# A gated block of layer norm, 8-bit matmul and routed LoRA on one core: four row tiles share the context load, and context codes are made from bytes inside f16 elements

**Trace summary.** The page is one execution under the profiler, slowest core; times in us unless marked ns, Lnnn a source line. Parts: engine busy times, 40 slices in busy tenths (PEclk is TensorE's granted clock), DMA queues, the critical chain, the costliest instruction groups (busy, mean ns, idle before and its releaser), DMA issues. The chain is left out here.

```text
span 421.7 us, 7130 instructions
## 1 busy us (share of the span) xinstructions
PE 355.9 (84%) x2352; PEld 207.1 (49%) x2352; DVE 314.9 (75%) x732; ACT 260.8 (62%) x240; POOL 85.6 (20%) x74
## 2 busy tenths in 40 slices
PE   0075569489898999989898999999999999999974
PEld 0032324265545454645555565656565656565552
DVE  2469994889877878787878777777777777676684
ACT  1757796578868585868777465656555565656150
POOL 1000000222222040403122222222313231314030
PEclk9999759779999999999999999999999999999986
DMA  4999980269474645465552322222322222312022
GB/s 143 331 400 426 427 371 2 99 209 307 185 234 133 210 145 189 181 184 173 195 203 101 100 103 101 99 99 99 99 99 99 99 99 99 102 50 101 0 101 100
DMA packets 22240, 68.51 MB, mean 162 GB/s; under 512 B 3204, under 2 KB 3716, under 8 KB 20100
## 3 DMA queue, kind: packets, MB, share of 16 engines
q1 hardware_dynamic: 22216, 68.20, 45.3%
HBM read 51.42 MB, written 16.78 MB: 162 GB/s over the span
## 5 line engine op out<-in xcount | busy, mean ns | idle before, releaser
L538 PE MATMUL ps_main<-q,q1T 128*128 128x512 f16 x928 | 212.1, 379 | 0.0
L538 PEld LDWEIGHTS ps_main<-q,q1T 128*128 128x128 f16 x928 | 87.7, 98 | 101.0 <-issue 7.0
L404 ACT ACTIVATE h_hi<-x,small_tile 128x1024 f16<-128x1024 f32 x32 | 39.4, 1233 | 61.6 <-DVE small_tile L825 61.6
L350 POOL TENSOR_TENSOR h_lo<-work,h_hi 128x1024 f16<-128x1024 f32 x31 | 66.7, 2151 | 46.1 <-ACT work L408 44.3
L809 DVE SCALAR_TENSOR_TENSOR x<-ps_main,small_tile,xt 128x512 f32<-128x512 f32 x60 | 44.7, 746 | 24.2 <-DMA out_x<-x 14.8
L787 DVE BATCH_NORM_STATS2 small_tile<-xt 128x6 f32<-128x512 f32 x64 | 40.7, 682 | 19.8 <-DMA xt<-in_x 19.8
L344 POOL TENSOR_TENSOR small_tile<-small_tile 128x1 f32<-128x1 f32 x16 | 8.8, 551 | 200.8 <-DVE small_tile L821 200.8
L390 ACT ACTIVATE x_byte<-xt,small_tile 128x1024 uint8<-128x1024 f32 x32 | 38.1, 1233 | 16.2 <-DVE small_tile L803 16.2
L814 DVE BATCH_NORM_STATS2 small_tile<-x 128x6 f32<-128x512 f32 x64 | 44.3, 692 | 1.7
L883 DVE TENSOR_TENSOR x<-ps_delta,x 128x512 f32<-128x512 f32 x64 | 42.3, 683 | 2.7 <-PE ps_delta L604 2.7
L383 ACT ACTIVATE ctx_stage<-ctx_stage,small_tile 128x1024 uint8<-128x1024 f32 x32 | 38.7, 1233 | 3.4 <-DMA ctx_stage<-in_ctx 3.4
(11 more groups left out here) (97 smaller groups left out, 367.8 us busy)
## 6 DMA issues: line engine op xcount, KB each, us to landing
xt<-in_x SPq DMA_DIRECT2D x32, 512.0 KB, 3.8
q<-in_ctx SPq DMA_DIRECT2D x16, 1024.0 KB, 18.0
ctx_stage<-in_ctx SPq DMA_DIRECT2D x32, 512.0 KB, 5.4
out_x<-x SPq DMA_DIRECT2D x64, 256.0 KB, 2.2
x<-in_L_ffn_A SPq DMA_DIRECT2D x1, 512.0 KB
x<-in_L_ffn_B SPq DMA_DIRECT2D x1, 512.0 KB, 14.9
small_tile<-in_L_xattn_x_scale SPq DMA_DIRECT2D x2, 0.5 KB, 4.0
small_tile<-in_L_xattn_x_zp SPq DMA_DIRECT2D x2, 0.5 KB, 4.3
```

The costliest lines, as they stand in the source:

```text
L350: nc.gpsimd.tensor_tensor(h_lo[:, h, :], work[:, h, :], h_hi[:, h, :], ALU.subtract).then_inc(h_lo_ready, 1)
L404: nc.scalar.activation(h_hi[:, h, :], x1[:, b % 2, half(h)], ACT.Identity, bias=h_bias[:, :], scale=h_rstd[:, :]).then_inc(h_hi_ready, 1)
L538: mm = pe.matmul(acc[:, :], q1T[:, b % 2, k, :], q2[:, batch(b), k, cols(n)], start=(k == 0), stop=(k == KT - 1))
```

**Timings so far.**

| what | value |
|---|---|
| median of 3 runs | 423.47 us (422.93 to 424.0) |
| the profiled execution's own time | 423.39 us |
| its span | 421.7 us |
| mean granted TensorE clock | 0.958 |
| TensorE busy | 355.9 us (84%) |
| VectorE busy | 314.9 us (75%) |
| ScalarE busy | 260.8 us (62%) |
| GpSimd busy | 85.6 us (20%) |
| DMA | 68.51 MB, mean 162 GB/s |

**Reference program.**

```python
def fake_quant(x, s, z):
    q = clip(round(x / s + z), 0, 255)
    return (q - z) * s

def lora(h, A, B, Wr):                    # h: rows x 2048
    logits = h @ Wr.T                     # rows x 4
    gates = softmax(keep_top_2(logits))
    mid = einsum('tf,erf->ter', h, A)
    return sum_e(gates * einsum('ter,eor->teo', mid, B) * 4.0)

x = x + tanh(g_xattn) * (fake_quant(layernorm(x), s1, z1) @ fake_quant(ctx, s2, z2))
x = x + tanh(g_ffn) * lora(layernorm(x), A, B, Wr)
```

**Change tried.** The program is rewritten, with these parts:

- The first four tiles share the context load. The context comes in half rows (1,024 columns). In the first pass each tile has two banks (columns 0 to 1023), in the second the same banks serve columns 1024 to 2047. An explicit order interleaves the rows of the four tiles, and then the later stages of tiles 0 to 3 with the products of tile 4 and on. Tiles from 9 on follow one loop body.
- Each of ScalarE's byte writes for the context goes into the low byte of an f16 element that holds 1024 (set once by GpSimd). VectorE reads these f16 elements and subtracts 1024 and the centre.
- `x` and the result share one ring of five tiles. High part, 8-bit codes and q1T copies are one instruction of 2,048 columns each instead of two of 1,024.
- A and the router are scaled by a power of two per row and held in two f16 parts instead of three bf16 parts, so `mid_hi` has 136 columns (204 before) and `mid_lo` 68 (136 before). The sums are scaled back by one more VectorE instruction.
- A, B and the router come in a layout that the host has put in order, in one load each; the six parameters come in one load. TensorE's transposes of the weights and VectorE's spreading and splitting of B go.
- Stores are of half a tile, not of a quarter, except in the last tile.

```diff
+            def scale_row(i):
+                act.wait_ge(row_loaded[unit_of[i]], 16 * (unit_turn(i)[1] + 1))
+                wait(act, row_coded, i - 1)
+                nc.scalar.activation(c_byte[:, i % 2, :], stage(i), ACT.Identity,
...
+            def code_row(i):
+                batch_of, k, h = place(i)
+                dve.wait_ge(row_scaled, i + 1)
+                nc.vector.tensor_scalar(q2[:, batch_of, k, half(h)], c_code[:, i % 2, :], low_centre[:, :], None, ALU.add).then_inc(row_coded, 1)
...
+            def rows(b, h, first, end, general):
...
+                for k in range(first, end):
+                    pe.wait_ge(row_coded, h * KT + k + 1)
+                    for n in (2 * h, 2 * h + 1):
+                        product(b, n, k, general)
...
-                mm = pe.matmul(ps_mid[:, 0:3 * J], hT[:, h, k, :], a_parts[:, kk, :, :].rearrange("p c j -> p (c j)"),
+                    mm = pe.matmul(ps_mid[:, 0:2 * J], hT[:, h, k, :], a_parts[:, kk, :, :].rearrange("p c j -> p (c j)"),
...
-                mm = pe.matmul(ps_mid[:, J:3 * J], hT[:, h, k, :], a_parts[:, kk, 0:2, :].rearrange("p c j -> p (c j)"),
+                    mm = pe.matmul(ps_mid[:, J:2 * J], hT[:, h, k, :], a_parts[:, kk, 0, :], start=False, stop=(kk == KT - 1))
...
+                turn_q1(0, 0)
+                rows(0, 0, 0, 4, general)
+                turn_q1(1, 0)
+                rows(0, 0, 4, 5, general)
+                rows(1, 0, 0, 1, general)
+                turn_q1(2, 0)
...
+                rows(3, 1, 7, 16, general)
+                turn_hi(0, 0)
+                turn_hi(0, 1)
+                main(4, 0, general, 0, 9)
+                mid_hi(0, 0)
...
+                for b in range(STEADY, TILES):
+                    main(b, 0, general, 0, 4)
+                    delta(b - 2, 0)
+                    delta(b - 2, 1)
+                    main(b, 0, general, 4)
+                    delta(b - 2, 2)
+                    delta(b - 2, 3)
+                    main(b, 1, general)
+                    turn_hi(b - 1, 0)
+                    turn_hi(b - 1, 1)
+                    main(b, 2, general, 0, 10)
+                    mid_hi(b - 1, 0)
+                    turn_lo(b - 1, 0)
+                    mid_hi(b - 1, 1)
+                    turn_lo(b - 1, 1)
+                    main(b, 2, general, 10)
+                    if b < LAST:
+                        turn_q1(b + 1, b - 1)
+                    mid_lo(b - 1, 0)
+                    mid_lo(b - 1, 1)
+                    main(b, 3, general, 0, 14)
+                    turn_gate(b - 1, min(b + 2, TILES))
+                    main(b, 3, general, 14)
```

More of the change, by code:

```diff
@@ L203, in wait @@
[L203 to L225, removed]
+        def wait(eng, s, value):
+            if value > 0:
+                eng.wait_ge(s, value)
@@ L256, in _ @@
         @block.sync
         def _(sp):
[L258 to L282, removed]
@@ new lines, in _ @@
+            load_x(1, 0)
+            load_x(1, 1)
+            load_row(2)
+            load_row(3)
+            load_x(2, 0)
+            load_x(2, 1)
+            load_row(4)
+            load_row(5)
+            load_x(3, 0)
+            load_x(3, 1)
+            for i in range(6, 16):
+                load_row(i)
+            load_a()
+            for i in range(16, 20):
+                load_row(i)
+            load_b()
+            for i in range(20, 32):
+                load_row(i)
+            load_x(4, 0)
@@ new lines, in _ @@
+            load_x(4, 1)
+            for i in range(32, 48):
+                load_row(i)
+            store(0, 0)
+            store(0, 1)
+            load_x(5, 0)
+            load_x(5, 1)
+            load_row(48)
+            load_row(49)
+            store(1, 0)
+            store(1, 1)
+            load_row(50)
+            load_row(51)
+            load_x(6, 0)
+            load_x(6, 1)
+            store(2, 0)
+            store(2, 1)
+            load_x(7, 0)
+            load_x(7, 1)
@@ new lines, in _ @@
+            load_row(52)
+            load_row(53)
+            store(3, 0)
+            store(3, 1)
+            load_row(54)
+            load_row(55)
+            load_x(8, 0)
+            load_x(8, 1)
+            load_row(56)
+            store(4, 0)
+            store(4, 1)
+            load_row(57)
+            load_x(9, 0)
+            load_x(9, 1)
+            for i in range(58, 62):
+                load_row(i)
+            store(5, 0)
+            load_row(62)
+            store(5, 1)
@@ new lines, in _ @@
+            for b in range(0, 4):
+                power_x(b)
+            split_a()
+            power_x(4)
+            power_h(0)
+            for b in range(1, 4):
+                power_h(b)
+                low_part(b - 1, 0)
+                low_part(b - 1, 1)
+            low_part(3, 0)
+            low_part(3, 1)
+            power_x(5)
+            for b in range(6, 8):
+                power_h(b - 2)
+                low_part(b - 2, 0)
+                power_x(b)
+                low_part(b - 2, 1)
@@ L368, in _ @@
+            power_h(6)
+            power_x(8)
+            low_part(6, 0)
+            low_part(6, 1)
+            power_x(9)
+            power_h(7)
+            low_part(7, 0)
+            low_part(7, 1)
+            for b in range(STEADY, TILES):
+                power_h(b - 1)
+                low_part(b - 1, 0)
+                low_part(b - 1, 1)
+                if b < LAST:
+                    power_x(b + 1)
+            power_h(LAST)
         @block.scalar
         def _(act):
-            act.wait_ge(par_loaded, 96)
+            act.wait_ge(par_loaded, 16)
@@ new lines, in _ @@
+            scale_row(8)
+            scale_x(3)
+            scale_row(9)
+            scale_row(10)
+            copy_q1T(3)
+            for i in range(11, 32):
+                scale_row(i)
+            scale_x(4)
+            scale_row(32)
+            scale_row(33)
+            copy_q1T(4)
+            high_part(0)
+            scale_row(34)
+            normal_half(0, 0)
+            copy_hiT(0, 0)
+            normal_half(0, 1)
+            copy_hiT(0, 1)
+            scale_row(35)
+            copy_loT(0)
@@ new lines, in _ @@
+            scale_row(45)
+            copy_loT(4)
+            scale_x(6)
+            scale_row(46)
+            scale_row(47)
+            copy_q1T(6)
+            gate_exp(4)
+            for i in range(48, 55):
+                scale_row(i)
+            high_part(5)
+            scale_row(55)
+            normal_half(5, 0)
+            copy_hiT(5, 0)
+            normal_half(5, 1)
+            copy_hiT(5, 1)
+            scale_row(56)
+            copy_loT(5)
+            scale_x(7)
+            scale_row(57)
@@ new lines, in _ @@
+            copy_q1T(7)
+            scale_row(58)
+            gate_exp(5)
+            scale_row(59)
+            high_part(6)
+            scale_row(60)
+            normal_half(6, 0)
+            copy_hiT(6, 0)
+            normal_half(6, 1)
+            copy_hiT(6, 1)
+            scale_row(61)
+            copy_loT(6)
+            scale_x(8)
+            scale_row(62)
+            copy_q1T(8)
+            gate_exp(6)
+            scale_row(63)
+            scale_x(9)
+            copy_q1T(9)
@@ new lines, in _ @@
+            high_part(7)
+            normal_half(7, 0)
+            copy_hiT(7, 0)
+            normal_half(7, 1)
+            copy_hiT(7, 1)
+            copy_loT(7)
+            gate_exp(7)
+            for b in range(STEADY, TILES):
+                high_part(b - 1)
+                normal_half(b - 1, 0)
+                normal_half(b - 1, 1)
+                copy_hiT(b - 1, 0)
+                copy_hiT(b - 1, 1)
+                if b < LAST:
+                    scale_x(b + 1)
+                copy_loT(b - 1)
+                if b < LAST:
+                    copy_q1T(b + 1)
+                gate_exp(b - 1)
@@ L516, in rests @@
                 r2 = [rest_part[:, c, 1:2].to_broadcast([P, BANK]) for c in range(3)]
-                for k in range(KT):
+                with pe.Fori(0, KT) as k:
                     for c in range(3):
                         pe.matmul(acc[:, :], r1[c], q2[:, batch(b), k, cols(n)], start=False, stop=False)
-                        pe.matmul(acc[:, :], q1T[:, b % 2, k, :], r2[c], start=False, stop=False)
+                        pe.matmul(acc[:, :], q1T_of(b)[:, k, :], r2[c], start=False, stop=False)
@@ new lines, in main, with turn_hi @@
+            def main(b, n, general, first=0, end=KT):
+                if first == 0:
+                    pe.wait_ge(x1_ready, parts_done(b, n - 2) if n >= 2 else parts_done(b - 1, n + 2))
+                    if n == 0:
+                        wait_q1T(pe, b)
+                for k in range(first, end):
+                    if b == PER_B and n % 2 == 0:
+                        pe.wait_ge(row_coded, 2 * KT + 2 * k + n // 2 + 1)
+                    product(b, n, k, general)
+            def turn_hi(b, h):
```

(273 more changed lines are left out.)

1335 lines of the change are left out of this document (735 added, 600 removed).

**Estimate beforehand.** The prediction took TensorE to bound the steady stage. Sixteen tiles at about 19.2 us (307 us), plus 17 start, 12 loading, 10 pile-up, 8 scattered waits, 14 end and 2 between span and time, gave 370 us, range 355 to 388.

**After the run.** The kernel now needs 8.0% less time.

The kernel after takes 389.48 us (388.51 to 390.88, 4 runs) against 423.38 us before (422.93 to 424.0). The ratio is 0.920, with a 95% interval of 0.917 to 0.923: 33.9 us less. The profiled execution took 389.89 us, with a span of 388.2 us.

The account below looks back on a forecast made before the run.

Parts of the forecast that it names:

- TensorE bounds the steady stage: Steady stage of the kernel before: TensorE is busy for 39.93 of 40 us, VectorE for 29.78, ScalarE for 23.25.
- Most of the gain lies in the loading stage: Context loading: TensorE, busy for 5.33 of 10 us at clock 0.57, gets four tiles' products on the same data.
- about 50 us at 420 GB/s: Loading batch 0's context (16.8 MB) and four tiles of x (4.2 MB); TensorE does most of four tiles' products meanwhile.
- A tile costs 19.2 us, 307 us for sixteen: Steady stage: a tile falls from 20.0 us to about 19.2, so sixteen tiles take 307 us.
- The saving: Dropping 68 columns from 32 small matmuls is worth at most about 0.8 us a tile; 0.6 was taken.
- The 63 us on top of sixteen tiles: Outside the tiles: 17 us start, 12 loading, 10 pile-up, 8 scattered waits, 14 end, 2 between span and time.
- the time before the first products: Start of the kernel: 17 us pass before TensorE's first products.
- rows awaited and a low clock in loading: Loading stage: 12 us lost to TensorE waiting for context rows and to a low clock.
- The waits of the pile-up: After loading: 10 us of waits while later stages of tiles 0 to 3 pile up on VectorE, ScalarE and GpSimd.
- The scattered waits: 8 us of scattered waits, added on top of the sixteen tiles.
- The end: Last tile: 14 us, where its chain leaves TensorE half idle.
- The strongest way to be slower that was named: First nine tiles: fixed order stalls, clock near 0.55 for some 100 us, costing about 60 us, giving about 430; slower 0.02.

**Why the prediction was mostly right in mechanism and too low in time.**

The prediction was 370 us with a range of 355 to 388; measured were 389.5 us. The main cause of the 33.9 us gain is that TensorE has more to multiply while the context is loaded and coded, and less to multiply per tile. With two tiles instead of four following the load, the kernel took 14.2 us more; with the 68 columns put back into each small matmul, 9.2 us more; with context codes from plain bytes, 4.7 us more; with all three undone, 29.0 us more. Some 4.8 us are left for the rest of the rewrite, which was not taken apart.

**TensorE bounds the steady stage: right.** It is busy for 40.00 of 40 us there. Putting the 68 columns back made a steady tile 0.89 us longer.

**Most of the gain lies in the loading stage: right.** Of the 33.5 us between the spans, 28.0 are won before tile 8's second normalisation. At that point the kernel is 14.05 us later with two tiles sharing, 3.9 with plain bytes and 2.1 with the wider small matmuls. The stage was sized through "about 50 us at 420 GB/s" for the load of batch 0, and that pace did not hold. DMA ran at that rate, but the last code of the batch was begun at 74.1 us: coding by ScalarE and VectorE, with the preparation of A and B in between, is slower than DMA. In the kernel before, it was begun at 65.3 us. This did not spoil the sum, since four tiles of products fill the longer load. The forecast had not foreseen that, so here it was lucky.

**A tile costs 19.2 us, 307 us for sixteen: of the terms of the sum, this is the one that failed most.** It measured 19.65 us, 314.4 us for sixteen, 7.4 of the 19.5 us that the forecast was too low. The error was in the start value. The prediction took 20.0 us a tile from 8 tiles' worth of low-part transposes in 160 us, a count that can be off by part of a tile at either end. The high-part transposes in the same window, 200 to 360 us of the kernel before, are only seven tiles' worth:

```profile
L549 PE MATMUL ps_turn<-ident_h,h_hi 128*128 128x128 f16 x112 | 7.4, 219 | 0.0
```

The starts of one instruction per tile (255.9 us for tile 8, 401.3 for tile 15) give 145.4 / 7 = 20.8. The saving was put too low: 0.8 us were taken, 1.1 were measured. The prediction read at most 0.8 us for the columns from 250 ns for 204 columns and 219 ns for 128. That is 31 ns for 76 columns, so 28 ns for 68, and 0.89 us for 32 matmuls, which is what the run with wider matmuls measured. The waits for the low part's copy, which the new order was to hide, did go: 11.0 us before, 0.7 after.

**The 63 us on top of sixteen tiles, for the start, loading, waits and the end, were 75 us.** The prediction put 17 us on the time before the first products and 12 us on rows awaited and a low clock in loading. Their sum came out near the 28.5 us measured by luck. The first product came at 23.2 us and not at 17. TensorE idled for 22.1 us up to it, but for only 4.8 us from there to 90 us, plus 1.6 us for the clock of 0.84 from 30 to 40 us: one term too low, the other too high. The waits of the pile-up (10 us) were too low by 5.5 us: TensorE idled for 13.0 us from 100 to 150 us, and its clock of 0.83 to 0.93 from 110 to 140 us costs another 2.5 (busy time times the missing share). GpSimd holding up VectorE has a part in it: with GpSimd's low parts cut to an eighth of their columns the kernel took 381.5 us, 8.1 less, and the idle time of that stretch fell to 7.1 us. Such a short low part is also ready 1.7 us sooner, and the two effects were not separated. Another 2.6 us of the 13.0 came while VectorE waited for a load of `x`. The scattered waits (8 us) were too high: 3.1 us idle from 160 to 240 us, none to 360, and 1.6 for a clock of 0.91 from 180 to 200 us. The end (14 us) was 13.7 us idle, plus 2.6 for a clock of 0.82.

**TensorE's busy time beyond sixteen steady tiles was put at nothing, and is 8 or 9 us.** All idle time is 57.0 us, the clock costs about 8, the difference of span and time is 1.7. With 314.4 that makes 381; the other 8 or 9 us lie within TensorE's busy time. About 1.6 of them are in the first products. Timeline of TensorE in the kernel after, eight products at the start and eight later ones:

```profile
23.15 3.46 PE L648 MATMUL ps_turn<-q,q1T 128*128 128x512 f16 x8 [4.21 <-issue]
...
139.03 1.89 PE L648 MATMUL ps_main<-q,q1T 128*128 128x512 f16 x8 [0.88 <-ACT q1T L450]
```

The granted clock was 0.99 from 20 to 30 us. What slowed them, and where the rest went, stays open.

**The end got longer by 2.9 us, which the prediction had not seen.** GpSimd raises one number per tile to a power, and the last of these marks the start of the end. It is at 364.80 us in the kernel after. Timeline of TensorE from there:

```profile
365.78 0.40 PE L730 MATMUL ps_delta<-lora_bT,gT_lo 128*128 128x512 f32 x1
370.97 0.77 PE L728 MATMUL ps_delta<-lora_bT,gT_hi 128*128 128x512 f32 x1 [4.79 <-DVE xr L1233]
371.53 0.63 PE L730 MATMUL ps_delta<-lora_bT,gT_lo 128*128 128x512 f32 x1
371.96 1.93 PE L682 MATMUL ps_turn<-ident_h,h_parts 128*128 128x128 f16 x16
```

In the kernel before it is at 401.25 us:

```profile
403.87 1.93 PE L549 MATMUL ps_turn<-ident_h,h_hi 128*128 128x128 f16 x16
```

The last tile's transposes begin 7.2 us after the power instead of 2.6. They stand behind a delta product that waits for VectorE to add a bank, and VectorE first makes the last tile's low parts (two of 1.22 us). This was read from the traces and not tried.

**The strongest way to be slower that was named, stalls of a fixed order at half clock for 100 us, came in small:** a stretch of 50 us, with 13.0 us idle and a clock no lower than 0.83.

**What to carry to other kernels.**

While a load is being paced by whatever engine, give TensorE several tiles' products on the same data; check what paces the load by when the last consumer of it ends, not by bytes over bandwidth. Read a period from the starts of one instruction per tile, over many tiles, and multiply only that. Work put off from the loading stage comes back in one heap. There an engine that looked free on average (VectorE was busy for 75 or 76% of the span) can be the bound, and so can whatever blocks it: another engine, or a load that its next instruction waits for.

**What the runs showed of the hardware.**

- Some VectorE instructions stood still while GpSimd's two-input instruction of 2.13 us ran: a product of two SBUF operands, 128x68 f32, took 2.10 us instead of 0.23, a 128x1024 coding from f16 to f16 2.11 instead of 0.48. Statistics of one SBUF operand did not: two took 1.28 us as usual. With GpSimd's instructions at 0.43 us the long ones disappeared in the same stretch. The Trainium skill, SBUF — State Buffer, section "SBUF: two separate sides", says that VectorE in a two-port mode or with two SBUF inputs and GpSimd take one shared port pair in turn, each for a whole instruction. The trace agrees.
- VectorE made 1,024 f16 codes from f16 in 0.47 to 0.48 us, and from uint8 in 0.74 to 0.75 us. The Trainium skill, VectorE: DVE Perf Modes, section "What auto-detection actually checks", has the fastest mode hang on 16-bit tensors in SBUF with step 1; the trace agrees in direction, and putting bytes inside f16 elements is a way to get there. ScalarE's byte write of 1,024 took 1.24 us with a step of two bytes, and 1.23 us contiguous in the kernel before, so the step cost next to nothing.
- 68 columns less in each of 32 matmuls returned 0.89 us a tile at full clock, 28 ns each, for matmuls of 204 and 136 columns cut to 136 and 68.
- TensorE's first instruction came at 17.9 us though its input was written at 14.2 us, and its first product at 23.2 us though its inputs were there at 21.3. The profile names no wait for either; what holds them is open.
